# Attention softmax: four single-head maxima in place of two single heads and a pair

**Profiler page.** How to read it: one execution, slowest core, us unless ns; L and a number is a source line. 1 busy time by engine, 2 the same in 40 slices (tenths; PEclk the granted TensorE clock), 3 DMA queues, 4 the chain that set the end, 5 groups by cost and what they waited for, 6 DMA issues and landing times. The chain is left out here.

```text
span 1210.9 us, 34287 instructions
## 1 busy us (share of the span) xinstructions
PE 1104.8 (91%) x13078; PEld 891.3 (74%) x13078; DVE 493.0 (41%) x1248; ACT 419.3 (35%) x949; POOL 492.5 (41%) x746
## 2 busy tenths in 40 slices
PE   2799889999999996989999999999999999999990
PEld 2566566777776774656677677799999999999990
DVE  2344377777777775562222222222222222222220
ACT  0234477777777774111111111122222222222210
POOL 2101235545545543016665100055545555555542
PEclk9899799999999998999999999999999999999995
DMA  2353423333333333012222412488888888888854
GB/s 71 104 179 98 137 74 122 111 118 123 109 118 122 110 118 87 22 33 60 60 64 83 125 60 66 160 222 230 217 222 221 217 226 213 224 218 223 217 138 130
DMA packets 111172, 164.98 MB, mean 136 GB/s; under 512 B 14984, under 2 KB 84312, under 8 KB 110824
## 3 DMA queue, kind: packets, MB, share of 16 engines
q1 hardware_dynamic: 91960, 142.68, 37.4%
q0 software_dynamic: 19056, 20.14, 10.6%
HBM read 130.91 MB, written 35.34 MB: 137 GB/s over the span
## 5 line engine op out<-in xcount | busy, mean ns | idle before, releaser
L603 POOL DMA_INDIRECT acc_dram<-ys,lists x87 | 137.6, 1582 | 282.0 <-DVE ys L989 142.2
L656 ACT ACTIVATE probs<-ps,nmax 128x212 f32<-128x212 f32 x432 | 165.6, 434 | 89.1 <-DVE nmax L788 86.4
L982 DVE TENSOR_TENSOR m_h<-m_sg,ps 128x512 f32<-128x512 f32 x87 | 59.9, 688 | 288.6 <-ACT m_sg L702 288.6
L1267 PE MATMUL ps<-xa,w13r 128*128 128x128 f32 x1392 | 169.7, 275 | 0.3 <-ACT xa L696 0.3
L1267 PEld LDWEIGHTS ps<-xa,w13r 128*128 128x128 f32 x1392 | 162.3, 192 | 0.5 <-issue 0.5
L1186 PE MATMUL ps<-c_x,sw13a_sb 64*128 64x384 f32 x768 | 145.7, 491 | 8.8 <-DVE s_h L952 4.5
L788 DVE TENSOR_REDUCE nmax<-ps 128x1 f32<-128x212 f32 x324 | 126.4, 446 | 56.1 <-PE ps L1092 56.0
L1283 PE MATMUL ps<-w_sb,m_h 128*128 x696 | 136.4, 339 | 0.0
L689 ACT ACTIVATE s_sg<-ps 128x384 f32<-128x384 f32 x96 | 47.1, 491 | 241.4 <-PE ps L1186 237.1
L1105 PE MATMUL ps<-ident_sb,probs 128*98 128x128 f32 x864 | 117.9, 280 | 12.9 <-ACT probsT L663 12.2
L702 ACT ACTIVATE m_sg<-ps 128x512 f32<-128x512 f32 x87 | 52.0, 597 | 219.1 <-PE ps L1272 209.1
(11 more groups left out here) (121 smaller groups left out, 1326.7 us busy)
## 6 DMA issues: line engine op xcount, KB each, us to landing
w13r<-in_w13a SPq DMA_DIRECT2D x87, 512.0 KB
w13r<-in_w13b SPq DMA_DIRECT2D x87, 256.0 KB
vst<-v_dram SPq DMA_DIRECT2D x144, 147.0 KB
v_dram<-a_v SPq DMA_DIRECT2D x12, 576.0 KB, 3.4
w_sb<-in_w SPq DMA_DIRECT2D x8, 768.0 KB, 5.9
xn_dram<-xn SPq DMA_DIRECT2D x36, 128.0 KB
a_x<-in_x SPq DMA_DIRECT2D x12, 288.0 KB, 3.9
x_p<-in_x SPq DMA_DIRECT2D x36, 96.0 KB
```

Source lines behind the costliest of these rows:

```text
L603: nc.gpsimd.indirect_dma_start(acc_dram, bass.IndirectOffsetOnAxis(ap=lists[:, j, 0:1], axis=0), ys[:, j % V8, :], None, compute_op=ALU.ad ...
L656: nc.scalar.activation(probs[:, batch % 2, r, :], ps[:, r, 0:NKEY], ACT.Exp, bias=nmax[:, batch % 2, r:r + 1]).then_inc(b_exp, 1)
L1267: mm(ps[:, g + k, 128 * f:128 * (f + 1)], w13r[:, j % RING, k, 128 * f:128 * (f + 1)], xa[:, j % 2, 0:128], start=f == 0, stop=False, skip ...
```

**Timings so far.**

| what | before |
|---|---|
| device time, median of 3 | 1215.55 us (1208.58 to 1224.61) |
| profiled execution, time / span | 1212.77 us / 1210.9 us |
| busy share of the span: PE, DVE, ACT, POOL | 91%, 41%, 35%, 41% |
| in attention, 180 to 420 us: PE, DVE, ACT | 223.1, 183.6, 179.6 of 240 us |
| exponentials, L656 | x432, 165.6 us busy, mean 434 ns, idle before 89.1 us, of it 86.4 for the maxima of L788 |
| maxima, L788 | x324, 126.4 us busy, idle before 56.1 us, of it 56.0 for TensorE's scores (L1092) |

**Reference program.**

```python
# x: (2, 48, 48, 192) float32; 12 heads of 16; 7x7 neighbourhood plus 16 register keys
q, k, v = qkv(layernorm(x))                      # 12 heads
scores = einsum('bnqe,bnke->bnqk', q, k_cat) * scale
scores = where(mask_cat, scores, -1e30)
attn = softmax(scores, axis=-1)                  # exp(scores - max over the keys) / sum
o = einsum('bnqk,bnke->bnqe', attn, v_cat)
x = x + o @ out_w.T + out_b
t = layernorm(x)
x = x + moe_top2_of_16(t) + shared_ffn(t)
```

**Change tried.** VectorE makes four reductions of one head each, where it made two of one head and one of two heads. Each raises the semaphore `b_nm` once, so a turn raises it four times and not three. The exponential of head r waits for the (r+1)-th of its turn.

```diff
             def exps(batch):
                 for r in range(4):
-                    act.wait_ge(b_nm, 3 * batch + min(r, 2) + 1)
+                    act.wait_ge(b_nm, 4 * batch + r + 1)
...
-                for lo, hi in ((0, 1), (1, 2), (2, 4)):
+                for lo, hi in ((0, 1), (1, 2), (2, 3), (3, 4)):
                     nc.vector.tensor_reduce(nmax[:, batch % 2, lo:hi], ps[:, lo:hi, 0:NKEY], AX.X, ALU.max,
                                             negate=True).then_inc(b_nm, 1)
```

**Effect.** The kernel now needs 0.71% less time.

| what | before | after |
|---|---|---|
| device time, median of 13 runs each | 1213.39 us | 1203.6 us |
| ratio, 95% interval | 1 | 0.9929 (0.9902 to 0.9956) |
| profiled execution, time / span | 1212.77 / 1210.9 us | 1199.58 / 1197.8 us |
| first to last start of a turn's scores (107 intervals) | 325.92 us | 318.11 us |
| the three turns of a tile, median: with the projection, with the gate, the third | 3.09, 2.99, 2.99 us | 3.09, 2.95, 2.86 us |

The ratio makes the change worth 0.71%, about 8.6 us. It leaves out three executions before and one after that took over 1.5% longer than the fastest of their kernel, so it is not the 9.8 us between the two medians. A turn is measured from the start of one block of score products (L1085) to the next. The last row holds the reading: one of three turns did not move, one gave 0.04 us and one 0.13.

What follows compares the result with a forecast made beforehand. The prediction took each of attention's 108 turns as a loop of scores, maxima and exponentials. Gains of 0.15, 0.12 and 0.03 us make 0.30 us a tile, 11 us over 36 tiles, giving 1205 us, range 1196 to 1215.

Steps and rivals of the forecast that it cites:

- The size of the wait: In attention's turns, the third exponential's wait: four exponentials take 1.41 us, not 1.56, so they end 0.15 us earlier.
- VectorE's price: VectorE's block of maxima in each attention turn grows from 1.17 to about 1.24 us, off the path.
- the slower kernel that the prediction saw: VectorE's 0.07 us lands on the path in all 108 turns and the exponentials gain nothing: 8 us, 1223 us.
- The turn that waits for the exponentials: The one turn of three where TensorE idles 0.30 us for the exponentials: all 0.15 us arrives.
- The turn with the gate: The turn that ends with the gate, where TensorE goes on without idling: only some 0.03 us arrives.
- In the turn with the projection about 0.12 arrives.: The attention turn that holds the output projection was to become about 0.12 us shorter.
- The sum: The three turns' gains together: 0.30 us a token tile, times 36 tiles, 11 us.

**Why the prediction was right, but for one of its three turns.**

**The cause.** The kernel became faster by 0.71% (0.9929, 0.9902 to 0.9956; 8.6 us), because in each of attention's 108 turns the third exponential no longer waits for a reduction over two heads. It started 1.21 us after the maxima began, behind a gap of ScalarE; now it overlaps the second, the block of four takes 1.42 us and not 1.56, and the next scores, which wait for that block, start earlier in the turns where TensorE is free. With the four single reductions kept but the third and fourth exponential made to wait for the last of them, the block took 1.62 us and the kernel 1.0028 (1.0000 to 1.0056) of the time before. With all four exponentials made to wait, a turn took 3.71 us in the median and the attention turns together 82 us more than with the change. The wait alone decides.

**The size of the wait: right.** The prediction found 0.15 us in a block that shows no idle time, from the overlap of 0.11 us between neighbours on ScalarE. Measured: 1.56 to 1.42, 0.14 us. The Trainium skill, page "ScalarE: Activation LUTs", section "What ACT_TABLE_LOAD costs", gives an overlap of about 93 ns for back-to-back activations. This trace shows somewhat more: three starts in 1.42 - 0.44 = 0.98 us are 0.327 us apart, at 0.439 us each an overlap of 0.11. The measured figure is the one used here.

**VectorE's price: right, and off the path.** Its block grew from 1.17 to 1.24 us as forecast, and the slower kernel that the prediction saw in these 0.07 us a turn did not come. In the turn behind the gate the 0.20 us that VectorE used to wait before the output's transpose is used up by it, yet the maxima start 0.97 us after the scores in all three turns, before and after. The Trainium skill, page "VectorE: DVE Perf Modes", section "Rules for kernel authors", says of chained operations to keep their count low. Here one operation more cost 0.07 us on VectorE, in time that this loop did not need, and gave 0.14 us on the path.

**The turn that waits for the exponentials: right.** Of 0.15 us all was to arrive; it went from 2.99 to 2.86 us.

**The turn with the gate: right in kind.** 0.03 us was forecast, 0.04 arrived (2.99 to 2.95), since TensorE's own queue then ends it. The same trace has a comparison: in the first tiles, where that turn does not yet have the gate's products, it takes 2.86 us. From the kernel after, the turn before and the turn with the first gate:

```profile
167.14 0.61 PE L1085 MATMUL ps<-k_win,q_T 32*64 32x212 f32 x16
...
169.39 0.42 PE L1147 MATMUL ps<-ident_sb,xn 128*96 128x128 f32 x2
170.00 0.62 PE L1085 MATMUL ps<-k_win,q_T 32*64 32x212 f32 x16 [0.19 <-ACT probs L656]
...
175.94 0.61 PE L1085 MATMUL ps<-k_win,q_T 32*64 32x212 f32 x16
...
178.44 0.52 PE L1155 MATMUL ps<-gate_sb,xn2T 96*128 96x16 f32 x4
178.88 0.61 PE L1085 MATMUL ps<-k_win,q_T 32*64 32x212 f32 x16
```

Without the gate TensorE idles 0.19 us for the exponentials (167.14 to 170.00); with it, it does not idle at all (175.94 to 178.88).

**The step that failed: "In the turn with the projection about 0.12 arrives."** The prediction gave no row for the 0.12. Nothing arrived; the turn is 3.09 us before and after, because TensorE's own work, with the projection in it, ends it and not the exponentials. The trace of the kernel before had the answer. These are its weight loads (PEld) and products (PE) at the end of that turn:

```profile
304.80 0.92 PE L1137 MATMUL ps<-wo_sb,oT 128*128 128x192 f32 x4
...
305.65 0.23 PEld L1085 LDWEIGHTS ps<-k_win,q_T 32*64 32x64 f32 x16 [0.23 <-ACT probs L656]
305.65 0.61 PE L1085 MATMUL ps<-k_win,q_T 32*64 32x212 f32 x16
```

The weight loads idle 0.23 us and the exponentials are named for it, but by its row TensorE is busy with the projection until 305.72, past the start of the scores. The kernel after has the same gap, 0.23 us, although its exponentials end 0.29 us ahead of the scores and not 0.15. With half the projection left out the turn took 2.99 us without the change and 2.86 with it, the full 0.13.

**The sum: one term too high, partly made up elsewhere.** 0.30 us a tile was forecast, 11 us in all. A full tile went from 9.07 to 8.90 us, about 0.17, and over 36 tiles that is 6 us. Measured in the profiled pair are 7.8 us between first and last scores. The rest lies in its first four intervals: 14.31 us before, 12.70 after, 1.6 us, where only some 0.5 us (four times 0.13) come from the shorter loop. The other 1.1 us go with TensorE's granted clock. About 0.4 of them the change cannot have given: in the profiled execution of the kernel before, the first block of scores already ran at the lower clock (1.01 us, after 0.62), and the changed code runs only behind it. In the remaining 0.7 us the clock came back earlier, at 146.2 us and not at 150.3, and the fourth block of scores took 1.01 us in the one and 0.61 in the other. Whether that belongs to the change is not shown.

Outside the score turns the profiled executions took 886.9 us before and 881.5 after. In the four other kernels traced it was 879.7 to 883.9, and the lowest was the kernel before with half the projection left out, which lacks the change. So these 5 us belong to the one execution of the kernel before and not to the change. Beyond that the later stages started earlier and kept their length, as forecast.

That 1203.6 us lies so near the predicted 1205 is in part luck. The prediction started from 1215.55 us, the median of three executions, and took off 10.6; the median of thirteen was 1213.39, and the change gave 8.6.

**What to carry to other kernels.**

- A run of instructions without idle time can still hide a wait. Compare the spacing of their starts with the spacing of the same engine where nothing holds it; here 0.14 us a turn was hidden in a block 100% busy but for 0.03 us.
- Split a producer where its consumer would ask for the next piece, and count the gain turn by turn: a shorter loop pays only in turns where the engine it feeds is idle. Here a third of them gave nothing.
- A gap of TensorE's weight loads with a releaser named is a wait only if the products have a gap too. Here 0.23 us of that kind stood in a turn that gave nothing.

**What was not expected of the hardware.**

In the traces of all six kernels TensorE's granted clock was for a while at the lower of its two levels (1.2 GHz and not 2.4) at the start of attention. A block's 16 score products took 1.01 us there and 0.61 or 0.62 at full clock. TensorE had idled 2.09 us ahead of the first scores, and idled another 2.1 to 3.0 us for the first exponentials. From the kernel before (first, second and fourth block):

```profile
137.03 1.01 PE L1085 MATMUL ps<-k_win,q_T 32*64 32x212 f32 x16 [2.09 <-POOL k_win L533]
140.43 1.01 PE L1085 MATMUL ps<-k_win,q_T 32*64 32x212 f32 x16 [2.22 <-ACT probs L656]
...
147.91 1.01 PE L1085 MATMUL ps<-k_win,q_T 32*64 32x212 f32 x16
```

From the kernel after (first, second and fourth block):

```profile
136.82 0.62 PE L1085 MATMUL ps<-k_win,q_T 32*64 32x212 f32 x16 [2.09 <-POOL k_win L533]
139.67 1.01 PE L1085 MATMUL ps<-k_win,q_T 32*64 32x212 f32 x16 [2.13 <-ACT probs L656]
...
146.66 0.61 PE L1085 MATMUL ps<-k_win,q_T 32*64 32x212 f32 x16
```

| kernel | usual turn | first scores at | clock fell at | came back at | granted, 140 to 160 us |
|---|---|---|---|---|---|
| before | 2.99 us | 137.0 us | 136.7 us | 150.3 us | 0.74 |
| before, half a projection | 2.99 us | 137.2 us | 138.4 us | 148.6 us | 0.78 |
| four reductions, joint wait | 3.06 us | 137.1 us | 139.3 us | 149.6 us | 0.76 |
| every exponential waits | 3.71 us | 136.2 us | 138.3 us | 148.5 us | 0.79 |
| after | 2.86 us | 136.8 us | 139.4 us | 146.2 us | 0.85 |
| after, half a projection | 2.86 us | 136.9 us | 138.9 us | 145.8 us | 0.86 |

In the two kernels with the shortest turns the full clock came back 9.4 and 8.8 us behind the first scores, in the others 11.5 to 13.3. But it did not simply follow the length of the loop: with turns of 3.71 us it took 12.4 us, less than the 13.3 of the kernel before. With turns of 3.71 us, in which TensorE idled for the exponentials every time (0.55 to 1.01 us around 305 to 313 us), the clock also fell four more times in the course of attention; from 179 to 183 us the granted clock was 0.57. In the other five kernels it was 1.00 from 160 to 440 us.

The Trainium skill, page "TensorE: Matmul & The Clock Gate", section "What's actually happening", says that activity is what releases the throttle. The six traces agree in so far as the clock fell around TensorE's idle time and came back while it worked. Each is one execution, and no run changed the activity there by itself, so why the clock came back when it did is not shown.
